# Two layers on eight cores: 64x64 tiles in entangling, a fold in 32x32 tiles, and keys and queries of head group two spread by TensorE

**Trace summary.** The page is one execution under the profiler, slowest core; times in us unless marked ns, Lnnn a source line. Parts: engine busy times, 40 slices in busy tenths (PEclk is TensorE's granted clock), DMA queues, the critical chain, the costliest instruction groups (busy, mean ns, idle before and its releaser), DMA issues.

```text
span 168.0 us, 3913 instructions; the slowest of 8 cores (164.0 to 168.0 us)
## 1 busy us (share of the span) xinstructions
PE 132.7 (79%) x1314; PEld 90.5 (54%) x1321; DVE 81.3 (48%) x199; ACT 82.8 (49%) x173; POOL 43.1 (26%) x69
## 2 busy tenths in 40 slices
PE   5777999676376689969940799999848899999970
PEld 2547876435254488626510334442314689899970
DVE  1588747583377830165770476666224362221142
ACT  3075787491454451144530297878821384434522
POOL 7100658985998000032021011231001000000000
PEclk9999999997555555599995589999999789999997
DMA  3930999716100000000425100000000000000001
GB/s 102 230 99 12 304 273 345 135 42 183 57 0 4 4 6 0 0 0 22 117 79 149 74 21 4 0 0 4 0 0 2 4 0 0 2 4 0 0 0 31
DMA packets 8763, 9.70 MB, mean 58 GB/s; under 512 B 4593, under 2 KB 7417, under 8 KB 8233
## 3 DMA queue, kind: packets, MB, share of 16 engines
q1 hardware_dynamic: 8601, 9.34, 19.3%
q10 hardware_dynamic: 144, 0.13, 0.3%
HBM read 8.48 MB, written 0.98 MB: 56 GB/s over the span
## 4 chain that ended last, share of the span: by engine, by line
PE 55%; issue 12%; DMA 9%; POOL 7%; DVE 7%; ACT 6%; SPq 2%; ACTq 1%; DVEq 0%; POOLq 0%
PE ps L816 9%; PE ps L835 8%; PE ps L688 6%; PE ps L700 5%; DMA Qs<-q_scratch 4%; PE ps L663 4%; PE ps L612 4%; PE ps L577 3%; PE ps L478 3%; PE ps L592 3%; DMA wqkvT_sb<-wqkvT 3%; DMA k_scratch<-U 2%; POOL states L427 2%; POOL Qblk L431 2%; PE ps L519 2%
## 5 line engine op out<-in xcount | busy, mean ns | idle before, releaser
L1327 DVE TENSOR_REDUCE neg_max<-ps 128x2 f32<-128x1024 f32 x16 | 19.1, 1221 | 11.9 <-PE ps L663 11.9
L1041 ACT ACTIVATE probs<-ps 128x512 f32<-128x512 f32 x32 | 18.4, 596 | 11.9 <-PE ps L688 11.2
L1061 ACT ACTIVATE Z<-ps,late_sb 128x256 f32<-128x256 f32 x32 | 13.3, 472 | 10.6 <-PE ps L816 10.4
L816 PE MATMUL ps<-M,w_sb 128*128 128x256 f32 x64 | 16.7, 412 | 0.0
L478 PE MATMUL ps<-idle 128*128 128x512 bf16 x41 | 13.9, 483 | 3.6 <-DVE idle L1079 1.9
L663 PE MATMUL ps<-states,Qs 128*128 128x512 bf16 x29 | 10.0, 427 | 7.4 <-DMA Qs<-q_scratch 6.6
L835 PEld LDWEIGHTS ps<-w_sb,Z 128*128 128x128 f32 x128 | 15.3, 192 | 0.4
L835 PE MATMUL ps<-w_sb,Z 128*128 128x128 f32 x128 | 15.5, 276 | 0.0
L816 PEld LDWEIGHTS ps<-M,w_sb 128*128 128x128 f32 x64 | 12.8, 209 | 1.8
L1421 DVE SCALAR_TENSOR_TENSOR sq<-ps,weight,sq 128x128 f32<-128x128 f32 x16 | 5.6, 351 | 16.5 <-PE ps L835 16.3
L688 PE MATMUL ps<-Qs,states 128*128 128x256 bf16 x64 | 12.7, 292 | 0.7 <-ACT Qs L1030 0.3
(11 more groups left out here) (211 smaller groups left out, 234.0 us busy)
## 6 DMA issues: line engine op xcount, KB each, us to landing
w_sb<-w SPq DMA_DIRECT2D x4, 1024.0 KB, 12.1
Z<-row_of SPq DMA_DIRECT2D x1, 864.0 KB, 6.0
states<-k_scratch SPq DMA_DIRECT2D x3, 288.0 KB
Qs<-q_scratch SPq DMA_DIRECT2D x3, 144.0 KB
k_scratch<-U SPq DMA_DIRECT2D x3, 128.0 KB
xT_sb<-xT SPq DMA_DIRECT2D x1, 256.0 KB, 3.9
x<-x_rows SPq DMA_DIRECT2D x1, 256.0 KB, 5.5
v_scratch<-vb SPq DMA_DIRECT2D x1, 256.0 KB, 4.6
```

Source lines behind the costliest of these rows:

```text
L816: mm = nc.tensor.matmul(ps[:, bank, c:c + OWN], w1[:, x, f * P:(f + 1) * P], hT[:], start=True, stop=True)
L1041: nc.scalar.activation(probs[:, g % 2, k, j:j + 2, :].rearrange("p j t -> p (j t)"), ps[:, TILE_BANKS[k % 2], :], ACT.Exp).then_inc(s_prob ...
L1061: nc.scalar.activation(hidden[:, x % 2, f, :], ps[:, bank, c:c + OWN], ACT.Gelu_apprx_tanh, bias=late[:, n:n + 1]).then_inc(s_gelu, 1)
L1327: nc.vector.tensor_reduce(neg_max[:, p % 2, j * NQ:(j + 1) * NQ], ps[:, 2 * (u % 2):2 * (u % 2) + 2, :], AX, ALU.max, negate=True).then_in ...
```

**Timings so far.**

| what | value |
|---|---|
| median of 3 runs | 169.75 us (169.69 to 170.58) |
| profiled execution, its own time | 169.54 us |
| its span on the slowest core (core 2) | 168.0 us |
| spans of all cores | 164.0 to 168.0 us |
| busy TensorE / ScalarE / VectorE / GpSimd | 132.7 / 82.8 / 81.3 / 43.1 us |
| first and last state product of entangling | start 18.81, end 37.16 us |
| first scores matmul | 39.54 us |
| last sign of the first layer (VectorE) | ends 61.72 us |
| first matmul of the second attention's key projection | 75.40 us |
| first-pass matmul of head 3 / head 4 | ends 85.83 / starts 93.27 us |
| end of the second attention, start of the experts | about 132 us |
| granted clock 14.4 to 39.5 / 39.5 to 66.5 / 93 to 118 / 132 to 168 us | 1.00 / 0.51 / 0.90 / 0.93 |

**Reference program.**

```python
def entangle(state, gates):                     # state: [B, S, head, channel], complex
    for depth in range(3):
        s1, s2 = state[:, :, :-1], state[:, :, 1:]
        ctrl = abs(s1) ** 2
        rot = cos(theta/2) * s2 + sin(theta/2) * exp(1j*phi) * conj(s2)
        new = ctrl * rot + (1 - ctrl) * s2      # per head i: from heads i and i + 1 of the depth before
        state = concatenate([new, state[:, :, -1:]], axis=2)
# first layer, per token, 4 circuits: scores over the 8x8 heads, softmax, root, times v,
# clipped magnitude with the sign, summed over circuits (the "fold"), then @ W_out.T + b_out
x = layernorm(x + first_layer(x))
h = x + attention(layernorm(x))                 # 16 heads of 8 channels, 512 keys
x = layernorm(x + h + sum_of_top2_experts(layernorm(h)))
```

**Modification.** Each 128x128 matmul of entangling becomes two on 64x64 tiles of TensorE. Odd heads are kept in swapped halves of the partitions for two of the three depths, so that of a turned state and a level, or of two neighbouring gates, one uses the tiles on the diagonal and the other those off it. The coefficients of the level are multiplied into its weights (`gained`, by GpSimd), so that ScalarE makes a chunk's factors of depths two and three in one instruction; two of four chunks are squared by VectorE. The fold becomes 64 matmuls on 32x32 tiles that write the transposed result, with no transposes behind them. Group two of the heads is spread by TensorE and copied by ScalarE as group one is. The spread matrix comes as bfloat16, and GpSimd's list, the banks and the order of some loads (the second half of the expert weights comes behind the scratch loads) change with it.

```diff
...
+SPREAD = 2
...
-        TURN_BANKS, LEVEL_BANKS = (0, 1, 2, 3), (4, 5, 6, 7)
...
+        SQUARED_BY_DVE = (1, 3)
...
+        def turn_bank(step, i):
+            return 4 * (step % 2) + (i + 1) % 2
+        def level_bank(step, i):
+            return turn_bank(step, i) + 2
...
+        HALF = P // 2
+        def placed(n, i):
+            return i % 2 if 0 < n < DEPTH and i < QH - 1 else 0
+        def turn_crosses(n, i):
+            return placed(n, i + 1) ^ placed(n + 1, i)
+        def level_crosses(n, i):
+            return placed(n, i) ^ placed(n + 1, i)
...
+        def gains(engine, n):
+            g = slice(n * N_ROT, (n + 1) * N_ROT)
+            engine.tensor_tensor(by_part(gained[:, g.start - N_ROT:g.stop - N_ROT]),
+                                 by_part(masks[:, 2, :].unsqueeze(1).to_broadcast([P, N_ROT, P])),
+                                 gain_of[:, g, :].unsqueeze(2).to_broadcast([P, N_ROT, P // 2, 2]),
+                                 ALU.mult).then_inc(s_gained, 1)
...
+            sp.wait_ge(s_turned, N_CHUNK)
+            sp.dma_start(row_of[:], a["row_of"]).then_inc(d_spread, 16)
...
-            for g in range(1, UNITS):
+            for g in range(SPREAD, UNITS):
...
+            experts(1)
...
+            spins(nc.gpsimd, 1)
             spins(nc.gpsimd, 2)
-            pool.wait_ge(s_vb, 1)
-            nc.gpsimd.tensor_tensor(vsq[:], vb[:], vb[:], ALU.mult).then_inc(s_vsq, 1)
+            pool.wait_ge(s_gains, 1)
+            gains(nc.gpsimd, 1)
+            gains(nc.gpsimd, 2)
...
-            then(nc.gpsimd.memset(Ks[64:P].rearrange("p g j t -> p (g j t)").bitcast(U32), TWO_ONES))
...
+            pool.wait_ge(s_sgn, 2 * len(AV_PIECES))
+            then(nc.gpsimd.memset(Ks[64:P].rearrange("p g j t -> p (g j t)").bitcast(U32), TWO_ONES))
...
+            def crossing(bank, columns, crosses, stationary, moving):
+                for half in range(2):
+                    r, to = slice(HALF * half, HALF * (half + 1)), half ^ crosses
+                    mm = nc.tensor.matmul(ps[HALF * to:HALF * (to + 1), bank, columns], stationary[r, r], moving[r],
+                                          start=True, stop=True)
+                return mm
...
+                src = U[n] if i + 1 < QH - 1 else U[1]
+                return crossing(bank, slice(0, 2 * P), crosses, spin[:, (n - 1) * N_ROT + i], src[:, 0:2, i + 1, :])
...
+                return crossing(bank, slice(0, 2 * P), crosses, gained[:, (n - 1) * N_ROT + i], square[:, i])
...
+            def entangled(step):
                 n, c = divmod(step, N_CHUNK)
-                g = GATES[c]
-                to = in_bank(LEVEL_BANKS[c], g)
-                if n == 0:
-                    pe.wait_ge(d_masks, 16)
-                    pe.wait_ge(s_ctrl0, 1 if c == 0 else 2)
-                    if LEVEL_BANKS[c] == V_BANK:
-                        pe.wait_ge(s_vb, 1)
-                    for k in range(2):
-                        mm = nc.tensor.matmul(to[:, :, k, :], masks[:, k, :], sq0[:, g, :], start=True, stop=True)
+                gates = range(GATES[c].start, GATES[c].stop)
+                if n == 1 and len(gates) == 2:
+                    before_turned(step)
+                    turned_gate(step, gates[0])
+                    before_level(step)
+                    level_gate(step, gates[0])
+                    turned_gate(step, gates[1]).then_inc(s_turned, 1)
+                    level_gate(step, gates[1]).then_inc(s_level, 1)
...
-                    pe.wait_ge(s_square, step - N_CHUNK + 1)
-                    pe.wait_ge(s_factor, step - N_CHUNK + 1)
-                    mm = nc.tensor.matmul(to, masks[:, 2, :], square[:, g], start=True, stop=True)
...
+                    before_turned(step)
+                    for i in gates:
+                        mm = turned_gate(step, i)
+                    mm.then_inc(s_turned, 1)
+                    before_level(step)
+                    for i in gates:
+                        mm = level_gate(step, i)
+                    mm.then_inc(s_level, 1)
...
-            for pair in range(2):
-                pe.wait_ge(s_sgn, 2 * (3 + pair))
-                for d in range(QD):
-                    mm = nc.tensor.matmul(ps[2 * BLK * pair:2 * BLK * (pair + 1), ROW_BANK, d::QD],
-                                          sgn[:, d, PAIRS_OF_TILES[pair]].rearrange("p g n -> p (g n)"), fold[:],
-                                          start=True, stop=True)
-            mm.then_inc(s_rows_ps, 1)
+            pe.wait_ge(s_sgn, 2 * NT)
+            for k in range(FOLD_COLS):
+                for q in range(NT):
+                    r = slice(BLK * q, BLK * (q + 1))
+                    for part in range(QD // FOLD_COLS):
+                        mm = nc.tensor.matmul(ps[BLK * part:BLK * (part + 1), FOLD_BANKS[q], 0:P], fold[r, k, :],
+                                              sgn[r, part * FOLD_COLS + k].rearrange("p g n -> p (g n)"),
+                                              start=k == 0, stop=k == FOLD_COLS - 1)
+            mm.then_inc(s_cols_ps, 1)
...
-            for q in range(NT):
-                mm = nc.tensor.transpose(ps[:, 3, q * P:(q + 1) * P], measT[:, q].rearrange("p i d -> p (i d)"), ident[:])
-            mm.then_inc(s_cols_ps, 1)
...
+            def spread_keys1(j):
+                if j < 2:
+                    pe.wait_ge(s_keys, j + 3)
+                else:
+                    pe.wait_ge(s_queries1 if j == 2 else s_keys1, j)
+                bank = TILE_BANKS[j] if j < 2 else CTX_BANK
+                for n in range(PARTS):
+                    mm = nc.tensor.matmul(ps[0:K_ROWS, bank, :], row_of_b[second, 0, j, n, :], parts_k[second, n, :],
+                                          start=n == 0, stop=n == PARTS - 1)
+                mm.then_inc(s_keys1_ps, 1)
...
+            spread_queries1(0)
             pass1(2)
+            spread_keys1(0)
             pass1(3)
+            spread_keys1(1)
...
+                if g == 0:
+                    spread_queries1(1)
                 context(g - 1, 2)
                 pass1(2 * (p + 2) + 1)
                 tile(p, 2)
+                if g == 0:
+                    spread_keys1(2)
                 maxima(p + 1)
                 context(g - 1, 3)
                 tile(p, 3)
+                if g == 0:
+                    spread_keys1(3)
...
-                    ins = nc.scalar.activation(factor[:, i], in_bank(LEVEL_BANKS[c], g)[:, i - g.start], ACT.Identity,
-                                               scale=gain[:, gate:gate + 1], bias=1.0)
...
+                nc.scalar.activation(factor[:, GATES[step % N_CHUNK]], level_of(step), ACT.Identity, bias=1.0).then_inc(s_factor, 1)
...
-            act.wait_ge(d_spread, 16)
-            nc.scalar.activation(row_of_b[:].rearrange("p v j n r -> p (v j n r)"), row_of[:], ACT.Copy).then_inc(s_spread_b, 1)
-            act.wait_ge(s_rows_ps, 1)
-            nc.scalar.activation(measT[:].rearrange("p q i d -> p (q i d)"), ps[:, ROW_BANK, :], ACT.Copy).then_inc(s_rows, 1)
...
+            nc.scalar.activation(measTT[:, NQ:NT], ps[:, FOLD_BANKS[NQ]:FOLD_BANKS[-1] + 1, 0:P], ACT.Copy).then_inc(s_cols, 1)
...
+            def copy_keys1(j):
+                act.wait_ge(s_keys1_ps, j + 1)
+                bank = TILE_BANKS[j] if j < 2 else CTX_BANK
+                nc.scalar.activation(Ks[0:K_ROWS, 1, j, :], ps[0:K_ROWS, bank, :], ACT.Copy).then_inc(s_keys1, 1)
+            def copy_queries1(pair):
+                act.wait_ge(s_queries1_ps, pair + 1)
+                nc.scalar.activation(Qs[0:K_ROWS, 1, 2 * pair:2 * pair + 2, :].rearrange("r j t -> r (j t)"),
...
-            spins(nc.vector, 1)
...
+            def squared(step):
+                n, c = divmod(step, N_CHUNK)
+                g = GATES[c]
+                dve.wait_ge(s_state, step - N_CHUNK + 1)
+                new = U[n][:, 0:2, g, :]
+                nc.vector.tensor_tensor(square[:, g].rearrange("p g a n -> p a g n"), new, new, ALU.mult).then_inc(s_square_dve, 1)
...
+            def v_signs(k, q):
+                dve.wait_ge(s_vsum, k + 1)
+                for t in range(q.start, q.stop):
+                    vb3 = vb[:, t].rearrange("p (j d) -> p j d", d=QD).bitcast(U32)
+                    ins = nc.vector.scalar_tensor_tensor(out=vb3, in0=v_sum[:, t].bitcast(U32).unsqueeze(1).to_broadcast([P, QH, QD]),
+                                                         scalar=SIGN_BIT, in1=vb3, op0=ALU.bitwise_and, op1=ALU.bitwise_xor)
+                ins.then_inc(s_vsign, 1)
...
+            nc.vector.tensor_copy(measTT[:, 0:NQ], ps[:, FOLD_BANKS[0]:FOLD_BANKS[NQ], 0:P]).then_inc(s_cols_dve, 1)
...
-    row_of = np.concatenate([row_of.reshape(MD * HPU, -1), np.zeros((P - MD * HPU, row_of[0, 0].size), np.float32)])
+    row_of = np.tile(row_of.reshape(MD * HPU, -1), (UNITS, 1))
+    row_of = np.ascontiguousarray((row_of.astype(np.uint32) * (ONE_BF16)).astype(np.uint16)).view(np.float32)
...
```

(133 more changed lines are left out.)

176 lines of the change are left out of this document (97 added, 79 removed).

**Outcome.** The kernel now needs 4.4% more time.

The changed kernel took 177.11 us (median of 5 runs, 176.31 to 178.2) against 169.75 us before: a ratio of 1.044, with a 95% interval of 1.038 to 1.050. It was forecast at 158.8 us. The profiled execution took 176.31 us, with a span of 174.8 us on its slowest core.

What follows compares the result with a forecast made beforehand. The prediction took the kernel as a chain of stages, three of them changed: 4 + 4.4 + 3.5 = 11.9 us saved, about 0.9 us lost to more TensorE instructions, giving 158.8 us, range 155.5 to 163.5.

Steps and rivals of the forecast that it cites:

- Entangling: Stage whose last state product ended at 37.16 us: TensorE's 13.5 us to about 7, ScalarE's factors to about 5; 4 us less.
- The fold: Between last sign and output projection: 128 instructions on 32x32 tiles take 2.6 us, projection begins at 65.2; 4.4 us less.
- The spread: Second attention: without group two's load, head 4's first-pass matmul starts near 87.5 us, 5.8 less; 3.5 net of added work.
- The experts: Expert stage of the kernel: its 36 us were to stay as they are.
- The way to the other side: If 64x64 tiles don't run side by side: some 18 us more against 8 saved, about 180 us; 0.04 chance of slower.

**Why the prediction was wrong.**

**The outcome.** The kernel became 7.4 us slower (169.75 to 177.11) by two costs that the prediction did not have, and they outweigh the gains. GpSimd's matrix products stretched VectorE's instructions ahead of entangling; and narrow spread matmuls let TensorE's granted clock fall to 1.2 GHz on some cores in the midst of the second attention. With GpSimd held back alone the changed kernel took 172.16 us, with the spread matmuls over all 128 rows alone 170.07, and with both 163.32, which is 0.966 times the time before (0.960 to 0.971). Those two make the whole difference between a loss of 4.4% and a gain of 3.4%.

**Entangling, forecast at 4 us less: 6.2 us more, the step that failed most.** The prediction took the last state product as the end of a stage whose start stays put. Its start moved from 17.94 to 22.52 us (core 0 of each). The change gives GpSimd four products of 128x896, where it had one, and all four run while VectorE still normalises and builds the first rotations; GpSimd was counted only at the end of the stage, where it is in fact no longer late. A norm product of VectorE took 2.72 us for 0.69 and another 2.17, and two rotation products took 2.19 for 0.68 and 2.04 for 0.55. All four have both operands in SBUF, while those that read PSUM kept 0.68. When GpSimd waited until VectorE had normalised, the four were back at their times of before, and the first state product started at 16.9 to 18.1 us on all cores.
The Trainium skill, "SBUF — State Buffer", section "SBUF: two separate sides", has a rule for this: a VectorE operation with two SBUF inputs and a GpSimd operation that reads SBUF take one shared pair of ports as an exclusive lock, and the later one is blocked until the other ends. By that rule the trace agrees: the stretched product starts at 9.61 us, 0.12 us behind GpSimd's first (9.49), which ends at 11.78, and itself ends 0.55 us after that, at 12.33. The three others end 0.4 to 0.6 us behind the end of a product of GpSimd too.

**Within entangling**, halving TensorE's 13.5 us and ScalarE's factors was to shorten it; from first to last product it grew from 18.3 to 19.9 us (core 0). The 64x64 tiles do run side by side, and TensorE's work for depths two and three fell from 12.8 to 8.6 us, but it was not what set the pace any more: TensorE's idle time behind VectorE's products grew from 1.4 to 4.0 us. All of the growth lies in the first depth. From the first product to the fifth it took 8.4 us for 6.3, and from there to the end 11.5 for 12.1. In the chain of the slowest core a pair of steps goes round like this (start, duration):

```profile
30.81 0.70 DVE Z L1304
31.51 0.35 issue
31.86 1.33 PE ps L551 x16
...
33.33 0.60 ACT M L1031
...
34.03 0.70 DVE Z L1304
34.73 0.35 issue
35.08 1.53 PE ps L551 x14
```

From a product to that of two steps later are 3.22 us here, 3.0 to 3.4 in the two rounds behind, and 4.3 and 4.0 ahead of it, in the first depth: these five rounds make 17.9 of its 19.7 us. The matmuls of a step wait for the product of the step two before it, since each step now takes four of the eight banks, where each chunk had two to itself and TensorE ran ahead. The old entangling, in a kernel with the new fold and spread, took 17.7 us on every core. That the banks make this difference is read from the chain and the code and was not shown by a run: adding such a wait to the old order made it 50 to 53 us, since there it lets only one step run at a time. No layout in which a step takes fewer banks was tried, nor VectorE's list without the squares that the change gives it. The granted clock does not explain it alone: it was low on core 0 from 22.9 to 26.3 us and nowhere in entangling before the change, but with GpSimd held back and the spread over all rows four cores kept the full clock throughout and took 19.7 us too (there with GpSimd's products beside it). With both of these the output projection started at 66.4 to 67.5 us, with the old entangling at 64.4 to 66.1: what gains 3.4% there is the fold and the spread, and not the new entangling.
The Trainium skill, "TensorEngine Tiling (Array Packing)", section "Restrictions and Gotchas", warns that tiles of different rows cannot use one PSUM bank at once. The trace does not agree here: the kernel writes both 64-row halves of a gate into one bank, and the 16 matmul instructions of the first two turned states start four at a time within 0.04 us, by the code two to a bank, and are all done in 0.69 us at the full clock. So it is not this rule but the kernel's own layout, one bank for each turned state and each level, that takes four banks.

**The fold, forecast at 4.4 us less: 2.6 us less** from the last state product to the output projection. From the last sign on it was to take 3.5 us and took 5.1, for 7.9 before. The mechanism held; what was mis-sized is the fold itself, put at 2.6 us. It took 4.0: 2.9 of work (23 ns for each instruction, not 20), and 1.13 in which TensorE stood still behind the 99th of 128 instructions, on every core (up to 1.68), for a reason that stays open.

**The spread, forecast at 3.5 us less: 2.6 us less on quiet cores, 2 to 5 us more on the three others.** The load's wait did go, as forecast: 47.0 us from key projection to attention output on quiet cores, for 49.6 before (medians). But the new matmuls span 32 of the array's 128 rows, and group one's, which had spanned all 128, were cut to 32 with them. On three of eight cores in the profiled run the clock fell to half at 85 to 92 us, for 14 to 20 us, and the stage took 51.8 to 54.5 us. That a filled wait could still lose the clock is what this step left out. The kernel's time is that of its slowest core, so what strikes three cores strikes the time. With zeros in the other 96 rows of both groups and all else the same, no core had it and every core took 46.5 us, 3.1 less than before, so that the forecast's 3.5 was nearly right once the clock held. With group two loaded from DRAM as before and group one still over 32 rows, all cores had the low clock, four of them from 6 to 7 us before the wait on, and the kernel took 173.19 us, 3.9 us less than with the spread.

**The experts, forecast unchanged:** 26.6 us before and after. **The way to the other side** that the prediction named, 64x64 tiles that don't run side by side, did not come; the kernel ended on that side by other ways.

**What to carry to other kernels.**

Work moved to an idle GpSimd is not free while VectorE reads two SBUF operands beside it: look at what VectorE runs in that very stretch, and start GpSimd behind it. When a wait is filled with small matmuls, look at the granted clock of every core there: a stretch that used to lose the clock while idle can lose it while busy, and rows of zeros cost no time here and kept it. Before halving an engine's work, name what sets the next step's start; here TensorE's 12.8 us fell to 8.6 and the stage grew all the same. When a change has several parts, run each alone: the new entangling, forecast at 4 us less, brought nothing even with its start mended.

**What was not expected of the hardware.**

- VectorE's products of 128x512 float32 with both operands in SBUF took 2.72 and 2.17 us under GpSimd's, 0.69 without; with one operand in PSUM 0.68 in both cases. It is not only products of two operands: with GpSimd held back to a later stretch, a 128x32 instruction of VectorE with one tensor from SBUF, and its result in SBUF, took 0.91 us under a product of GpSimd for 0.18 without, and ended 0.05 us behind it.
- Spread matmuls over 32 rows (72 columns of weights, 256 or 512 columns moving) left three of eight cores at 1.2 GHz for 14 to 20 us, though TensorE had been busy all of the 7 us before on the core that was struck longest; the five others kept 2.4 GHz with the same instructions. Over 128 rows, with zeros in 96, all eight kept it, and the matmuls took no longer (378 to 379 ns for 376 to 378 with 512 columns moving, 272 for 270 with 256, at the full clock). Why one core is struck and another not is open.
- The 16 matmul instructions on 64x64 tiles for the first two turned states start four at a time within 0.04 us, by the code two of the four into each of two banks, and are done in 0.69 us; at the lower clock the same 16 take 1.15.
